# Value products of an attention block: both halves in one run on TensorE, behind the third group of the shared experts

**Profiler page.** One profiled execution on the slowest core, in us unless ns is written; L12 is line 12 of the kernel. 1 busy time (PEld: TensorE's weight loads), 2 busy tenths in 40 slices (PEclk: granted clock), 3 DMA queues, 4 the chain that ended last, 5 costly groups with the idle time before them and its releaser, 6 DMA issues.

```text
span 1227.6 us, 49397 instructions
## 1 busy us (share of the span) xinstructions
PE 1137.0 (93%) x19051; PEld 1044.5 (85%) x19052; DVE 864.0 (70%) x2153; ACT 556.0 (45%) x1262; POOL 268.8 (22%) x249
## 2 busy tenths in 40 slices
PE   4799999999999999999999999999997888898786
PEld 3699999999999999999999999999896666676665
DVE  4577777777777777777777777777666666666565
ACT  2444444444444444444444444444335555555453
POOL 0400000000000000000000000000016665666564
PEclk9699999999999999999999999999998998898889
DMA  5012222221122212211222222222133333333331
GB/s 188 15 54 88 69 81 60 60 64 60 60 79 74 81 60 60 64 60 60 85 70 80 60 60 64 60 60 78 54 65 97 110 110 106 96 97 113 98 109 31
DMA packets 80829, 93.33 MB, mean 76 GB/s; under 512 B 21548, under 2 KB 64720, under 8 KB 80788
## 3 DMA queue, kind: packets, MB, share of 16 engines
q1 hardware_dynamic: 68516, 63.63, 17.9%
q0 software_dynamic: 12272, 29.15, 7.9%
HBM read 58.55 MB, written 36.15 MB: 77 GB/s over the span
## 4 chain that ended last, share of the span: by engine, by line
PE 85%; another core or an unknown queue 4%; issue 3%; DVE 3%; ACT 3%; ACTq 1%; DMA 0%; SPq 0%; POOL 0%; DVEq 0%; POOLq 0%
PE bank L567 29%; PE bank L578 15%; PE bank L702 7%; PE bank L482 6%; PE bank L500 5%; PE bank L468 5%; PE bank L715 5%; PE bank L522 5%; PE bank L535 3%; PE bank L514 2%; ACT sb_gu_hi_w L831 1%; PE bank L690 1%; PE bank L723 1%; ACTq L224 1%
## 5 line engine op out<-in xcount | busy, mean ns | idle before, releaser
L567 PE MATMUL bank<-sb_y_hi,sb_gu_hi_w 128*128 128x256 f32 x1024 | 290.6, 284 | 2.6 <-DVE sb_y_lo L1080 1.8
L567 PE MATMUL bank<-sb_y_lo,sb_gu_hi_w 128*128 128x256 f32 x1024 | 288.2, 281 | 0.7 <-issue 0.7
L567 PE MATMUL bank<-sb_y_hi,sb_gu_lo_w 128*128 128x256 f32 x1024 | 287.6, 281 | 0.0
L371 POOL DMA_INDIRECT slot_table<-sb_tokid,sb_slot x64 | 62.2, 973 | 798.8 <-DVE sb_hid L1089 756.7
L825 ACT ACTIVATE sb_hid_hi<-sb_hid 128x256 fp32r<-128x256 f32 x256 | 106.2, 415 | 276.6 <-DVE sb_hid L1089 216.0
L567 PEld LDWEIGHTS bank<-sb_y_hi,sb_gu_hi_w 128*128 128x128 f32 x1024 | 193.1, 189 | 6.2 <-issue 1.6
L567 PEld LDWEIGHTS bank<-sb_y_hi,sb_gu_lo_w 128*128 128x128 f32 x1024 | 193.0, 188 | 0.8 <-issue 0.8
L567 PEld LDWEIGHTS bank<-sb_y_lo,sb_gu_hi_w 128*128 128x128 f32 x1024 | 192.9, 188 | 0.0
L1085 DVE SCALAR_TENSOR_TENSOR sb_silu<-sb_silu,bank 128x256 f32<-128x256 f32 x256 | 106.3, 415 | 111.8 <-ACT sb_silu L819 111.8
L578 PE MATMUL bank<-sb_down_hi,sb_hid_hi 128*128 128x256 f32 x512 | 167.3, 327 | 3.8 <-DVE sb_hid_lo L1095 2.0
L1095 DVE TENSOR_TENSOR sb_hid_lo<-sb_hid,sb_hid_hi 128x256 fp32r<-128x256 f32 x256 | 105.9, 414 | 63.1 <-ACT sb_hid_hi L825 59.5
(11 more groups left out here) (140 smaller groups left out, 2137.4 us busy)
## 6 DMA issues: line engine op xcount, KB each, us to landing
sb_arena<-in_xT SPq DMA_DIRECT2D x32, 256.0 KB, 2.8
routed_rows<-sb_ys SPq DMA_DIRECT2D x32, 256.0 KB, 2.2
y_rows<-sb_ys SPq DMA_DIRECT2D x32, 256.0 KB, 2.4
sb_base<-in_x SPq DMA_DIRECT2D x32, 256.0 KB
sb_e_gu<-in_gate_up SPq DMA_DIRECT2D x32, 256.0 KB
routed_rows<-sb_base SPq DMA_DIRECT2D x32, 256.0 KB, 2.2
sb_e_down<-in_down SPq DMA_DIRECT2D x32, 128.0 KB
sb_arena<-demod_rows SPq DMA_DIRECT2D x31, 128.0 KB
```

Source lines behind the costliest of these rows:

```text
L567: last = mm(ps_gu[j % 2][:, h * F:(h + 1) * F], w[:, j // JG, k, lo:lo + P], a[:, k, :], start=(k == 0 and n == 0), stop=(k == KT - 1 and ...
```

**Starting point.**

- time, median of 3 runs: 1232.7 us (1232.17 to 1233.12)
- the profiled execution, its own time: 1229.44 us
- its span: 1227.6 us
- PE busy: 1137.0 us (93%)
- DVE busy: 864.0 us (70%)
- ACT busy: 556.0 us (45%)
- share of PE in the chain that ended last: 85%
- mean of one weight load of `shared_in` (PEld, L567): 188 to 189 ns

**Computes.**

```python
kx = modulated_linear(x, s, k_aff_w, k_aff_b, k_w, k_b).reshape(B, N, H, D)   # 32, 256, 16, 16
scores = jnp.einsum('bnhd,bnjd->bnhj', kx, kx) / math.sqrt(D)
A = jax.nn.softmax(scores, axis=-1)
out = jnp.einsum('bnhj,bnjd->bnhd', A, kx).reshape(B, N, F)      # the value products
y = modulated_linear(out, s, o_aff_w, o_aff_b, o_w, o_b)
...
shared = jax.nn.silu(hidden @ shared_gate_w.T) * (hidden @ shared_up_w.T) @ shared_down_w.T
expert_sum = ...   # top-1 of 16 routed experts, scaled by a sigmoid
return x + (shared + expert_sum)
```

**Patch.** In every period with attention, the first half of the value products moves from ahead of the third input group to directly ahead of their second half.

```diff
                 if after:
                     shared_out(b - 1, 7)
-                if attend_on:
-                    attend(n, 0)
                 shared_in(b, 2)
                 if not listing:
                     route_rank(b)
                 if attend_on:
+                    attend(n, 0)
                     attend(n, 1)
                 shared_out(b, 0)
                 shared_in(b, 3)
```

**Forecast.** TensorE was taken to set the pace. Per batch, 0.32 to 0.51 us of wait less 0.32 us saved leaves 0 to 0.19; the middle, 0.1 us times 31, adds 3 us to 1232.7, giving 1235.9 us, range 1231 to 1241.

**Outcome.** Run time stayed within half a per cent, up by 0.25%.

The changed kernel took 1232.72 us (median of 42 runs, 1227.1 to 1238.77), the kernel before 1230.63 us on the same occasions (42 runs, 1221.81 to 1234.94). The ratio is 1.0025, with a 95% interval of 1.0014 to 1.0036: slower by 1230.63 times 0.0025, about 3.1 us (1.7 to 4.4). The two medians alone lie 2.1 us apart, which is inside this interval.

What follows compares the result with a forecast made beforehand.

Steps and rivals of the forecast that it cites:

- TensorE's own stream sets the pace: Across the 32 batches TensorE's instructions stand back to back, so only what the move does to its stream counts.
- The prediction's one wait of 0.8 us: Over 810 us, TensorE's expert-group matmuls waited only once, 0.8 us, on VectorE's hidden product.
- The saving of the joined run: First half of the value products: 1.22 us alone, 0.90 us appended to the other half; about 0.32 us saved per batch.
- The wait, forecast at 0.32 to 0.51 us: Third input group, moved up, waits for VectorE's hidden product: at least 0.32 us, up to 0.51 with the weight load.
- the 0.04 forecast: Hop from VectorE's hidden product to the next engine before the third input group: about 0.04 us.
- the 0.19 us allowed for the weight load: Third input group's weight load, 189 ns on the page, lies open in part behind the wait.
- the wait returns in every batch: VectorE runs without a gap there and starts after TensorE's earlier groups, so the third input group's wait recurs every batch.
- The sum, 0.1 us times 31, or 3 us: Net per batch 0 to 0.19 us lost, wait less saving; the middle, 0.1 us, times 31 is 3 us.
- The strongest way to the other side: Hidden product moves ahead or bank is free in time: no wait, 1222.8 us; faster by over 0.2% given 0.16.

**Why the prediction was right.**

The main cause of the slowdown is a wait that the moved half of the value products had covered. The third input group overwrites the bank from which VectorE makes the first group's hidden product. With 64 small value products between the last output group of the batch before (the eighth, though the prediction calls it the seventh) and this input group, TensorE came to it late enough; with these moved behind it, TensorE came too early and stood, in 27 periods between 100 and 910 us in which it had not stood there before. The wait costs 0.44 us a period, and the joined run of 128 value products pays back only 0.30 to 0.32. With only VectorE's order altered, so that this product is made ahead of the keys' bias addition, the changed kernel took 1220.74 us, ratio 0.9921 (0.9898 to 0.9945) to the kernel before, and its period fell from 27.34 to 26.91 us. The same order in the kernel before left the time as it was (ratio 0.9996, 0.9979 to 1.0013).

- That TensorE's own stream sets the pace, so that only its steps count: it held. VectorE's busy time changed by 2.0 us over the span and ScalarE's by 0.5, and the period moved with TensorE's sum. The prediction's one wait of 0.8 us is the one for the hidden product; the input groups also waited twice for an operand from VectorE, 0.6 us together, before and after alike.
- The saving of the joined run, forecast at 0.32 us a batch: by the timeline of after it is 1.22 - 0.90 = 0.32; by the kernel in which the wait was taken away it is 0.30 (27.21 to 26.91 us). By the Trainium skill's page "TensorEngine Tiling (Array Packing)", Key Properties, a change of the tiling mode drains TensorE. The trace agrees that each change costs: the way in is 0.21 us from start to start (528.63 to 528.84 before) where an even stream takes 0.12, and a group behind the run took 1.62 us instead of 1.42. No row here shows a drain itself.
- The wait, forecast at 0.32 to 0.51 us, with 0.42 as the middle of it: 0.44. It is made of the lateness of VectorE's product, 0.27 us (it ended at 504.82, where the group could have started at 504.43 + 0.12 = 504.55), 0.06 us from that end to the start of the group, and a slow restart: the second matmul came 0.23 us after the first, where 0.12 is the rule. So the step to the next engine was 0.06 us instead of the 0.04 forecast, and of the 0.19 us allowed for the weight load 0.11 came. In an even stream the weight load starts 0.11 us ahead of its matmul, when the matmul before it starts (load 523.95, own matmul 524.06 us, with VectorE's order altered); behind the wait both start at 504.88 us, as the load had to wait too. The Trainium skill, "TensorE: Matmul & The Clock Gate", in "Architectural detail: the array is 16× 32×32, not 1× 128×128", says that the queue can pull weight loads ahead of matmuls in flight; the trace agrees for the even stream.
- That the wait returns in every batch, because VectorE's start hangs on TensorE's earlier groups: it held in 28 of the 31 batches, all but the first and the last two. The periods of after are 27.34 to 27.36 us almost throughout; had the wait been caught up, they would have gone back to 27.21 or less.
- The sum, 0.1 us times 31, or 3 us: 0.44 - 0.32 = 0.12 by the timeline, 0.13 by the periods, 3.1 us by the ratio (1.7 to 4.4). That the sum came out so close is partly luck: it is the difference of two terms three to four times as large, the wait's size was the middle of an estimate, and 0.1 us more or less in either term would have doubled the loss or left none. The time forecast, 1235.9 us, was counted from the 1232.7 us of 3 runs; 42 runs put the kernel before at 1230.63 us, so the measured time, 1232.72 us, lies 3.2 us under the forecast though the shift came out as forecast.
- The strongest way to the other side, no wait and 31 times 0.32 us saved, 1222.8 us: it did not come of itself, but it is what the altered order on VectorE brought about, 9.0 us less than the kernel before on the same chip.

One thing is open. With the joined run placed ahead of the third input group, where it covers the wait itself, the period fell to 26.98 us, but the whole kernel took 1229.39 us against 1229.73 (ratio 0.9994, 0.9974 to 1.0015). 0.10 us of each period is explained by the seam behind the rank products (the routing's small matmuls), described below. In the one trace of this order the rest went in single places: a stop of TensorE of 1.84 us (0.86 before) with 3.41 us at a granted clock of 0.50 behind it, 2.2 us in the first two and the last two periods, and 1.3 us behind the last batch. Whether its other executions lost their time there too is not settled.

**What to carry to other kernels.**

Work that stands between a producer and the wait for it may be paying for itself by covering that wait. Before moving it, take the end of the producer and the start that the waiting instruction would then have, and count the restart too: 0.27 us of lateness became 0.44 us here. Where the wait costs more than the move saves, look at the order on the producer's engine: swapping two operations of VectorE, with no work saved there, turned a loss of 0.25% into a gain of 0.8%, and alone it was worth nothing.

**What the runs showed of the hardware that was not expected.**

- What it costs to leave a run of 32x32 matmuls depends on what follows. By the pieces of the chain, a group of 128x256 matmuls directly behind the run took 0.20 us more than in an even stream, and the first of the small bf16 rank products directly behind it 0.09 us more (0.12 for 0.03). These pieces reach to modelled ends; what counts is that the group costs 0.11 us more than the rank product. That is its second matmul, 0.22 us behind the first (529.87 and 530.09 us in the kernel before) where 0.12 is the rule, nearly the restart of 0.23 us behind the wait. A group directly behind the rank products took 0.10 us more (0.80 for 0.70).
- With the first half moved behind the third group but kept apart from the second by the rank products, the wait was there in full and the kernel took 1238.08 us, ratio 1.0071 (1.0046 to 1.0096); the period grew by 0.32 us and not by 0.44, which is this difference between the two ways out.
- In one execution, with the joined run ahead of the third group, TensorE stood for 1.84 us near 204 us, and the granted clock behind it was 0.50 (1.2 GHz) for 3.41 us. The input group there took 2.73 us instead of 1.62, its matmuls 0.21 us from start to start instead of 0.12. No other kept trace shows this level between 100 and 910 us.
